# Interleaving the two matmul phases of a quantized feed-forward layer

### What does this kernel compute?

```python
def float2fix(x, mantissa_bits):
    s = jnp.float32(2.0 ** mantissa_bits)
    q = jnp.round(x * s) / s
    return x + jax.lax.stop_gradient(q - x)
...
def _L0_ffn_ref(x, w1, b1, w2, b2):        # dim 1024, ff_dim 4096
    h = jnp.einsum('bsd,df->bsf', x, w1) + b1
    h = float2fix(h, MANT_BITS)            # 8 bits
    h = pwlin_gelu_basic(h, MANT_BITS, MANT_BITS)
    h = float2fix(h, MANT_BITS)
    out = jnp.einsum('bsf,fd->bsd', h, w2) + b2
    return float2fix(out, MANT_BITS)

x = L0_attn_x                              # (4, 4096, 1024) f32
xn = _layernorm(x, axis=-1)
x = x + _L0_attn_ref(xn, ...) + _L0_ffn_ref(xn, ...)
```

### What was edited?

The output matmuls of a chunk are split in two halves of four matmuls, P = 0 (the first two row tiles of a group) and P = 1 (the other two), each with four PSUM banks; they are put in a queue, and each iteration of the hidden loop takes up to two of them from it after its own eight matmuls. P = 0 of a group is queued chunk by chunk, P = 1 after the group's last chunk, so that most of it runs in the next group's hidden loop; what is left after the last group runs at the end. Each half loads W2's chunks again (256 loads in place of 128), with waits on given counts. The hidden matmuls rotate through four PSUM banks in place of six, and the output tiles have scratch of their own (`FT2`).

```diff
+        nc.sbuf_tensor("FT2", [128, 4, 1024], F32),
...
-    def w2_load(fc):
-        def f(e, fc=fc):
-            return e.dma_start(out=W2C[:, fc % 2, :],
-                               in_=w2bf[fc * 128:(fc + 1) * 128, :])
-        ev("sync", f, waits=[s_wf, s_omm], incs=[(s_w2l, 16)])
...
+    pend_o = deque()
+
+    def drain_o(nmax):
+        c = 0
+        while pend_o and c < nmax:
+            pend_o.popleft()()
+            c += 1
+
+    def w2_load_g(odx, fcl):
+        def f(e, odx=odx, fcl=fcl):
+            return e.dma_start(out=W2C[:, odx % 2, :],
+                               in_=w2bf[fcl * 128:(fcl + 1) * 128, :])
+        ev("sync", f, waits=[s_wf, (s_w2l, s_w2l.n)] +
+           ([(s_omm, ommg[odx - 2])] if odx >= 2 else []),
+           incs=[(s_w2l, 16)])
+        w2ln[odx] = s_w2l.n
+
+    def emit_foq(tg, P):
+        for tcl in range(2):
+            tc = 2 * P + tcl
+
+            def foq(e, tcl=tcl, tc=tc):
+                A = FT2[:, 0, :]
+                Bf = FT2[:, 1, :]
+                OUT = FT2[:, 2 + tc % 2, :]
+                psl = PS[:, 2048 + tcl * 1024:2048 + (tcl + 1) * 1024]
...
+            ev("vector", foq, waits=[s_omm, s_oadd, s_rcp],
+               incs=[(s_oev, 1)])
+            oi = tg * 4 + tc
+            ev("gpsimd", (lambda e, oi=oi, tc=tc: e.dma_start(
+                out=outd[oi * 128:(oi + 1) * 128, :],
+                in_=FT2[:, 2 + tc % 2, :], accum_op=ALU.add)),
+               waits=[s_oev, s_xout], incs=[(s_oadd, 16)])
+
+    def mk_fo(tg, P, fc):
+        odx = tg * 64 + P * 32 + fc
+        jb = tg * 32 + fc
+
+        def go():
+            if fc == 0:
+                w2_load_g(odx, fc)
+                w2_load_g(odx + 1, fc + 1)
+
+            def fo(e, tg=tg, P=P, fc=fc, odx=odx):
+                ins = None
+                for tcl in range(2):
+                    tc = 2 * P + tcl
+                    for oh in range(2):
+                        ins = e.matmul(
+                            PS[:, 2048 + tcl * 1024 + oh * 512:
+                               2048 + tcl * 1024 + oh * 512 + 512],
+                            HQ[:, fc, tc * 128:(tc + 1) * 128],
+                            W2C[:, odx % 2, oh * 512:(oh + 1) * 512],
+                            start=(fc == 0), stop=(fc == 31))
+                return ins
+            ev("tensor", fo,
+               waits=[(s_fhq, fhq_hist[jb]), s_oev, (s_w2l, w2ln[odx])],
+               incs=[(s_omm, 1)])
+            ommg[odx] = s_omm.n
+            if fc + 2 < 32:
+                w2_load_g(odx + 2, fc + 2)
+            if fc == 31:
+                emit_foq(tg, P)
+        return go
...
-            bkh = PS[:, (jb % 6) * 512:(jb % 6) * 512 + 512]
+            bkh = PS[:, (jb % 4) * 512:(jb % 4) * 512 + 512]
...
-            whl = [s_oev, s_tr]
-            if jb >= 6:
-                whl.append((s_hev, hev_hist[jb - 6]))
+            whl = [s_tr]
+            if jb >= 4:
+                whl.append((s_hev, hev_hist[jb - 4]))
...
             ev("tensor", fh, waits=whl, incs=[(s_hmm, 1)])
+            drain_o(2)
             if fc + 2 < 32:
                 w1_load(fc + 2)
...
-            ev("vector", fvc1, waits=[s_hev, s_oadd] +
+            ev("vector", fvc1, waits=[s_hev] +
...
                 ev("vector", fvc2, waits=[(s_fgp, fgp_hist[jb])] +
-                   ([(s_omm, omm_hist[(tg - 1) * 32 + fc])] if tg >= 1
+                   ([(s_omm, ommg[(tg - 1) * 64 + 32 + fc])] if tg >= 1
                     else []),
                    incs=[(s_fhq, 1)])
                 fhq_hist[jb] = s_fhq.n
+                pend_o.append(mk_fo(tg, 0, fc))
+                if fc == 31:
+                    for fc2 in range(32):
+                        pend_o.append(mk_fo(tg, 1, fc2))
...
-        w2_load(0)
-        w2_load(1)
-        for fc in range(32):
-            def fo(e, fc=fc):
...
-            wol_ = [s_fhq, s_oev]
-            if fc < 2:
-                wol_.append((s_w2l, s_w2l.n))
-            else:
-                wol_.append(s_w2l)
-            ev("tensor", fo, waits=wol_, incs=[(s_omm, 1)])
...
+    while pend_o:
+        pend_o.popleft()()
```

More of the change, by code:

```diff
@@ L541, in build_program @@
     ]
-    HQ, FT, W1C, W2C, b2t, b1t, cgel = [cm.__enter__() for cm in c_cms]
+    (HQ, FT, W1C, W2C, FT2, b2t, b1t,
+     cgel) = [cm.__enter__() for cm in c_cms]
     ev("sync", (lambda e: e.dma_start(out=b2t[:], in_=b2bcd)),
@@ L559, in ft @@
         return FT[:, 8 * p + slot, :]
-    def ft2(slotpair, p):
-        s0 = 8 * p + 2 * slotpair
-        return FT[:, s0:s0 + 2, :].rearrange("p a b -> p (a b)")
     def w1_load(fc):
@@ L570, in w1_load @@
         ev("sync", f, waits=[s_wf, s_hmm], incs=[(s_w1l, 16)])
-    def w2_load(fc):
-        def f(e, fc=fc):
-            return e.dma_start(out=W2C[:, fc % 2, :],
-                               in_=w2bf[fc * 128:(fc + 1) * 128, :])
-        ev("sync", f, waits=[s_wf, s_omm], incs=[(s_w2l, 16)])
-    hev_hist, fv_hist, fgp_hist, fhq_hist, omm_hist = {}, {}, {}, {}, {}
+    hev_hist, fv_hist, fgp_hist, fhq_hist = {}, {}, {}, {}
+    ommg, w2ln = {}, {}
     pend_v = [None]
     pend_s = [None]
+    from collections import deque
@@ new lines, in emit_foq @@
+    def emit_foq(tg, P):
[6 more added lines that the diff above has]
+                psl = PS[:, 2048 + tcl * 1024:2048 + (tcl + 1) * 1024]
+                vhz(e, e.scalar_tensor_tensor(A, psl, 256.0, b2t[:],
+                                              ALU.mult, ALU.add))
+                vhz(e, e.tensor_scalar(Bf, A, MAGIC, -MAGIC,
+                                       ALU.add, ALU.add))
+                vhz(e, e.scalar_tensor_tensor(A, A, -0.5, Bf,
+                                              ALU.add, ALU.max))
+                return e.tensor_scalar(OUT, A, 1.0 / 256.0, -64.0,
+                                       ALU.mult, ALU.add)
+            ev("vector", foq, waits=[s_omm, s_oadd, s_rcp],
[5 more added lines that the diff above has]
+               waits=[s_oev, s_xout], incs=[(s_oadd, 16)])
```

### Where does the old version spend its time?

The page is one execution under the profiler, slowest core; times in us unless marked ns, Lnnn a source line. Parts: engine busy times, 40 slices in busy tenths (PEclk is TensorE's granted clock), DMA queues, the critical chain, the costliest instruction groups (busy, mean ns, idle before and its releaser), DMA issues.

```text
span 5266.1 us, 36212 instructions; the slowest of 8 cores (5234.5 to 5266.1 us)
## 1 busy us (share of the span) xinstructions
PE 2133.5 (41%) x7010; PEld 832.4 (16%) x7072; DVE 2444.7 (46%) x4454; ACT 1137.9 (22%) x1957; POOL 415.4 (8%) x352
## 2 busy tenths in 40 slices
PE   1111053152535253525352534455544554555545
PEld 0000011010111011101110112222222222222222
DVE  1222230287048705860585045555555555555551
ACT  1111111021002101210121023333333333333330
POOL 1000000032013201320131000000000000000001
PEclk8555567555655566556655656666666666666668
DMA  5222315610121012101210134444444444444454
GB/s 96 59 56 70 99 32 67 81 40 17 43 47 40 18 44 48 38 18 43 48 42 16 42 56 78 82 76 82 78 83 77 84 76 81 80 76 76 76 92 64
DMA packets 864675, 319.07 MB, mean 61 GB/s; under 512 B 829776, under 2 KB 832336, under 8 KB 863952
## 3 DMA queue, kind: packets, MB, share of 16 engines
q1 hardware_dynamic: 852752, 276.32, 25.4%
q0 software_dynamic: 11712, 40.44, 5.7%
HBM read 141.12 MB, written 41.94 MB: 35 GB/s over the span
## 4 chain that ended last, share of the span: by engine, by line
DVE 31%; DMA 23%; PE 19%; issue 15%; ACT 5%; another core or an unknown queue 3%; DVEq 1%; SPq 1%; ACTq 0%; POOL 0%; POOLq 0%
DMA PT<-Ebuf 8%; PE ps L705 8%; DVE u_t L887 6%; DMA W2C<-w2bf 6%; PE ps L968 4%; DVE FT L674 4%; DMA xtile<-xb 2%; ACT Ebuf L874 2%; DVE FT L669 2%; PE ps L844 2%; DVE FT L626 2%; DVE FT L632 2%; DVE Ebuf L918 2%; PE ps L779 2%
## 5 line engine op out<-in xcount | busy, mean ns | idle before, releaser
L887 DVE TENSOR_REDUCE u_t<-Ebuf 128x1 f32<-128x1536 bf16 (+3 forms) x480 | 644.4, 1354 | 337.0 <-ACT Ebuf L874 336.9
L874 ACT ACTIVATE Ebuf<-ps 128x1536 bf16<-128x1536 f32 (+3 forms) x480 | 544.4, 1136 | 945.8 <-DVE ps L862 816.8
L593 PE MATMUL ps<-xnTq,W1C 128*128 128x512 bf16 x1003 | 439.9, 613 | 694.8 <-DMA W1C<-w1bf 508.1
L844 PE MATMUL ps<-kasm,qh 96*128 96x512 bf16 (+1 forms) x1152 | 444.3, 497 | 632.1 <-ACT Ebuf L874 611.6
L705 PE MATMUL ps<-W2C,HQ 128*128 128x512 bf16 x1004 | 418.4, 589 | 633.3 <-DMA W2C<-w2bf 340.5
L968 PE MATMUL ps<-PT,vtok 128*64 128x256 bf16 x2304 | 452.2, 381 | 337.6 <-DMA PT<-Ebuf 335.2
L968 PEld LDWEIGHTS ps<-PT,vtok 128*64 128x64 bf16 x2304 | 351.4, 158 | 483.7 <-issue 425.6
L726 DVE SCALAR_TENSOR_TENSOR FT<-ps,b2t 128x1024 f32<-128x1024 f32 x16 | 19.6, 1225 | 840.3 <-PE ps L705 764.3
L862 DVE TENSOR_TENSOR ps<-ps,m12sb 128x128 f32<-128x128 f32 x512 | 123.8, 288 | 375.9 <-PE ps L844 375.9
L608 ACT ACTIVATE FT<-ps,b1t 128x512 f32<-128x512 f32 x128 | 85.8, 670 | 951.1 <-PE ps L593 946.2
L593 PEld LDWEIGHTS ps<-xnTq,W1C 128*128 128x128 bf16 x1024 | 130.2, 136 | 1002.8 <-issue 999.0
(11 more groups left out here) (93 smaller groups left out, 2119.0 us busy)
## 6 DMA issues: line engine op xcount, KB each, us to landing
W1C<-w1bf SPq DMA_DIRECT2D x128, 256.0 KB, 2.9
W2C<-w2bf SPq DMA_DIRECT2D x128, 256.0 KB, 2.6
xtile<-xb SPq DMA_DIRECT2D x32, 512.0 KB, 4.1
xtile<-xq SPq DMA_DIRECT2D x16, 512.0 KB, 3.6
out<-xtile SPq DMA_DIRECT2D x16, 512.0 KB, 3.0
w1bf<-w POOLq DMA_DIRECT2D x8, 1024.0 KB, 42.2
w2bf<-w POOLq DMA_DIRECT2D x8, 1024.0 KB, 113.7
out<-FT POOLq DMA_DIRECT2D x16, 512.0 KB, 5.4
```

The lines of the kernel that those rows point to most:

```text
L593: ins = e.matmul(bkh, W1C[:, fc % 2, dc, :], XNQ[:, dc, tg * 512:(tg + 1) * 512], start=(dc == 0), stop=(dc == 7))
L844: ins = e.matmul(PS[:, (tb + m) * 512:(tb + m) * 512 + wd], QH[0:96, hp, oi * 128:(oi + 1) * 128], KA[0:96, hp, gs + m * 512:gs + m * 512 ...
L874: return e.activation(EB[:, slotE, gs:gs + gl], PS[:, tb * 512:tb * 512 + gl], AF.Exp, scale=SCALE96, accum_out=u_t[:, ub + gi:ub + gi + 1])
L887: ub=ub, gi=gi: e.reduce_max(u_t[:, ub + 3 + gi:ub + 4 + gi], EB[:, slotE, gs:gs + gl], axis=AX.X)),
```

### How fast was the old version?

| | |
|---|---|
| time, median of 3 runs | 5276.95 us (5272.23 to 5277.13) |
| profiled execution, its own time | 5267.85 us |
| profiled execution, span of the slowest core | 5266.1 us |
| TensorE busy | 2133.5 us (41%) |
| VectorE busy | 2444.7 us (46%) |
| ScalarE busy | 1137.9 us (22%) |
| W1C loads | 128 of 256 KB, 2.9 us from issue to landing (median) |
| W2C loads | 128 of 256 KB, 2.6 us from issue to landing (median) |
| accumulating output stores of this layer | 16 of 512 KB, 5.4 us to landing (median) |

### Faster or slower?

New time over old: 0.9123, so faster.

| | before | after |
|---|---|---|
| time, median | 5272.4 us (8 runs) | 4808.9 us (8 runs, 4805.0 to 4822.8) |
| ratio, 95% interval | | 0.9123 (0.9113 to 0.9133) |
| profiled execution: its own time, span | 5267.85, 5266.1 us | 4814.89, 4813.2 us |
| feed-forward layer, first matmul to the start of attention | 1,010 to 3,080 us | 1,012 to 2,622 us |
| W1C loads, issue to landing (median) | 2.9 us | 3.4 us |

What follows compares the result with a forecast made beforehand. The prediction took the matmuls, W2C issue and W1C load of each interleaved iteration to bound the feed-forward stage: 307 + 3 x 413 + 130 = 1,676 us against 2,080, a gain near 400 us, hence 4,875 us, range 4,740 to 5,000.

Steps and rivals of the forecast that it cites:

- 190 us of output phase leave the path four times: Feed-forward stage: output matmuls moved into the hidden iterations take the 190 us output phase off the path in four groups.
- One iteration of the interleaved loop, forecast 12.3 us: Interleaved hidden loop: matmuls, W2C issue delay and W1C load in sequence, about 12.3 us, above VectorE's 9 us.
- sixteen matmuls at the lower clock (7.1 us): First term of the interleaved iteration: its sixteen hidden and output matmuls take 7.1 us.
- about 1 us until the second W2C load may issue: Second term of the iteration: on SyncE the second W2C load waits for the first, about 1 us.
- a W1C load of some 4 us: Last term of the iteration: W1C load queued behind two W2C loads, 3.1 us alone, some 4 us shared.
- 413 us forecast: Each of the three later groups: 395 us plus some 18 us of waiting for output tiles.
- The first group: First group of the feed-forward stage: one half-step an iteration, about 307 us.
- the half-steps left over at the end: After the last group: 34 half-steps alone at the W2C load's pace, with two output stretches, 130 us.
- The sum, 1,676 us: Whole feed-forward stage: 307 + 3 x 413 + 130 = 1,676 us against 2,080, a gain near 400 us.
- The W1C wait: Hidden matmuls still wait for the newest W1C load, now queued on SyncE behind two W2C loads; iteration about 12.3 us.
- VectorE's own 9 us: Hidden loop: VectorE's iteration, 288 over 32; VectorE pacing most iterations would give the low end of the range.
- The way to end slower: Interleaved loop: two weight loads and output stalls wholly in series, 17 us an iteration, about 5,320 us; slower 0.03.

### Why was the prediction right, and what it didn't see?

- **Outcome.** Forecast: 4,875 us in a range of 4,740 to 5,000. Measured: 4808.9 us against 5272.4 us, ratio 0.9123 (0.9113 to 0.9133). Direction, range and mechanism held; the gain was 463 us instead of the 400 us forecast.

- **Main cause, measured apart.** The output phase in the kernel before took 190 us a group because its matmuls waited for the newest W2C load, so that matmuls and loads ran one after the other. With the wait put right and the phases still apart, the kernel took 4876.6 us, 0.9233 of the time before: 7.7% of the 8.8% gained. With the phases interleaved and the old wait kept, it took 5041.0 us, 0.9544, 4.6%. The two gains don't add up, since both take away the same output phase. On top of the right wait, this form of interleaving adds 1.1% (0.9233 to 0.9123).

- **What interleaving could be worth** is hidden by the W1C load, which it puts on the path. With that load issued ahead of the output matmuls in the interleaved kernel, the ratio is 0.8640, and this is 5.9% of the time before below the right wait alone. No run frees the W1C load with the phases apart, but there is little to free there: with the right W2C wait alone, VectorE waited for hidden chunks for only 2.0 us in the second group's hidden phase of 292 us.

- **"190 us of output phase leave the path four times."** True as a description, and the prediction named the wait as the reason for those 190 us. What it didn't ask is how long that phase is once the wait is right: 90 us in the kernel with the right wait alone, where TensorE is also granted a higher clock (0.95 instead of 0.62). Most of the 190 us needed no interleaving to go.

- **One iteration of the interleaved loop, forecast 12.3 us: the mis-sized term.** It measured 11.55 us on average over six. The forecast added sixteen matmuls at the lower clock (7.1 us), about 1 us until the second W2C load may issue, and a W1C load of some 4 us beside that one, an estimate that no row of the kernel before shows. The matmuls took 5.7 us, because a part of the output matmuls ran at the higher clock, and 2.4 us passed from their end to the W1C load's issue, where the forecast had about 1. The chain goes through the first half-step (four output matmuls) and the W2C load that follows it, and the second half-step runs under that load, off the chain. So the W1C load was issued 8.05 us into the iteration against 8.1 forecast: two misses that cancelled. The W1C load itself took 3.3 to 3.4 us where 4 was put: this is the mis-sized term, and with 0.2 us by which the forecast's terms fall short of its 12.3 it makes up nearly all of the difference. A group of 389 us stands against 413 us forecast, three times 24 us. The first group (313 us against 307) and the half-steps left over at the end (130 against 130) were right. The sum, 1,676 us, met 1,610 us.

- **The W1C wait as the new limit.** The prediction kept this wait for the newest load in view as what holds the iteration above VectorE's own 9 us, and this is shown: with the W1C load issued ahead of the half-steps the kernel takes 4564.0 us (0.8640), with the hidden matmuls waiting for their own W1C load only, 4558.5 us (0.8630). Either edit brings a full group from 389 to 312 us, for 265 of which VectorE is busy. So the change gave back about 250 us (0.9123 to 0.864 of 5,272 us) to a load at the end of a queue and a wait for it that came one chunk too early.

- **The way to end slower** (all loads and stalls in series, 17 us an iteration) didn't come about. Even with the old W2C wait put back, an iteration is about 13.5 us and the kernel takes 0.9544 of the time before.

- **Waiting late.** The Trainium skill ("DMA: Bandwidth & Descriptors", Rules for kernel authors) says to issue a DMA early, compute, and wait on its semaphore late. The runs agree and put a price on the last part: the loads were issued two chunks ahead all the time, and the wait that came too early cost 7.7% for W2C in the kernel before. The same page of the Trainium skill (Why a DMA increments its semaphore by 16 and not by 1) warns that a count is no proof of landing when two DMAs in flight share a semaphore. No run here shows that. Wherever a given count is waited for (W2C in the change, and each right wait in the runs), every load first waits for the one before it, so that no two loads of that stream are in flight on its semaphore.

### What carries over to other kernels?

Before phases are interleaved, look at why the idle engine is idle: a two-buffer load whose consumer waits for "all loads issued so far" is no double buffer, and the wait for the right count, a few lines, was worth 7.7% here, most of what the rewrite gained as it stood. When work of two streams is merged, follow the order in the issuing queue as well as on the engines: a load that was off the path came onto it because it stood behind the other stream's loads and its consumer waited for the newest one. Moving one call ahead took another 4.8% of the time before (0.9123 to 0.8640), more than half of what the whole change had gained, and only then did the interleaving show its worth.

### What did the runs show of the hardware?

The clock that TensorE was granted differed between the two forms of the output phase, and with it what set the pace. In the output phase of the kernel before, with 2.8 us of idle time between them, eight matmuls of 512 columns mostly took 3.2 to 3.57 us: all or most of them at 1.2 GHz, the lower of the two levels, with a mean granted clock of 0.62 over the phase. With the W2C wait put right alone they took 1.89 us with 0.8 us of idle time: 2.4 GHz, granted 0.95 over the phase. A chunk went from 5.9 us (190 over 32) to 2.8 us (90 over 32). At 3.57 us the matmuls would have taken longer than the load's 2.7 us.

A short idle time did not bring the higher level by itself. In the half-steps left over at the end, four matmuls at a time took 1.86 us, mostly with 0.7 to 1.0 us of idle time between them, and stayed at the lower level (granted 0.51 over the stretch). The two streams have about the same period, busy time and idle time, but twice as many matmuls per load in the faster one. They also start differently: the fast one with sixteen matmuls back to back (6.46 us), the slow one with eight (3.41 us) and then a wait of 3.2 us. Which of these decides is not shown. In either stream a W2C load sets the pace, about 2.75 us, so that at the end the lower clock cost nothing.

The doubled W2C traffic lengthened the loads a little: that load's landing went from 2.6 to 2.7 us and the W1C load's, now close behind it, from 2.9 to 3.4 us. In the kernel after the W1C load is on the chain, so its 0.5 us count, some 50 us over 96 iterations by an estimate. With the W1C load moved ahead it still takes 3.3 us, but off the chain, and the kernel is faster with the DMA engines busier: their share is 0.13 (hidden phase) and 0.15 (output phase) before, 0.28 in a full group after, and 0.36 with that load moved.
